# The bias of a recurrence: in its two tanh instructions, or in PSUM by three matmuls per chunk

**Trace summary.** One profiled execution on the slowest core, in us unless ns is written; L12 is line 12 of the kernel. 1 busy time (PEld: TensorE's weight loads), 2 busy tenths in 40 slices (PEclk: granted clock), 3 DMA queues, 4 the chain that ended last, 5 costly groups with the idle time before them and its releaser, 6 DMA issues.

```text
span 507.8 us, 13678 instructions
## 1 busy us (share of the span) xinstructions
PE 439.1 (86%) x4612; PEld 322.5 (64%) x4612; DVE 349.1 (69%) x1890; ACT 254.0 (50%) x1220; POOL 71.3 (14%) x53
## 2 busy tenths in 40 slices
PE   3579999999899987777998998998998998997765
PEld 1267787788655545666767767767767766665432
DVE  2777655556722485888788788788788788787441
ACT  2233433333145555555765765765765765643534
POOL 1755666665000000000000000000000000000000
PEclk9999999999899998555555555555555555555556
DMA  7100000000000000000000000000000000000000
GB/s 224 38 1 2 2 0 0 0 1 1 1 1 1 1 1 1 2 3 1 2 2 12 2 3 10 0 0 10 0 0 10 0 0 12 3 1 11 1 3 21
DMA packets 5948, 4.89 MB, mean 10 GB/s; under 512 B 2354, under 2 KB 5108, under 8 KB 5908
## 3 DMA queue, kind: packets, MB, share of 16 engines
q1 hardware_dynamic: 5188, 4.04, 2.7%
q10 hardware_dynamic: 720, 0.34, 0.2%
HBM read 3.33 MB, written 1.05 MB: 9 GB/s over the span
## 4 chain that ended last, share of the span: by engine, by line
PE 62%; DVE 25%; ACT 6%; issue 4%; DMA 1%; DVEq 0%; ACTq 0%
PE psum L599 7%; PE psum L570 5%; PE psum L561 5%; PE psum L451 4%; PE psum L588 4%; PE psum L491 3%; DVE hg_hi L1283 3%; PE psum L551 2%; PE psum L368 2%; PE psum L567 2%; PE psum L484 2%; PE psum L433 2%; PE psum L571 2%; PE psum L686 2%; DVE hg_lo L1287 2%
## 5 line engine op out<-in xcount | busy, mean ns | idle before, releaser
L567 PEld LDWEIGHTS psum<-hg_hi,w_lo 128*128 128x128 f16 x254 | 28.1, 111 | 52.4 <-DVE hg_hi L1283 47.1
L808 ACT ACTIVATE g_r<-psum 128x16 f32<-128x16 f32 x128 | 23.4, 183 | 72.9 <-PE psum L571 71.2
L567 PE MATMUL psum<-hg_hi,w_lo 128*128 128x16 f16 x254 | 42.8, 189 | 17.1 <-DVE hg_hi L1283 17.1
L599 PE MATMUL psum<-relu,w_d 128*64 128x256 f32 x128 | 43.8, 662 | 1.2 <-ACT relu L869 1.2
L1226 DVE TENSOR_TENSOR rh_hi<-g_r,hg 128x16 f16<-128x16 f32 x127 | 22.2, 174 | 32.2 <-ACT g_r L808 30.6
L828 ACT ACTIVATE add<-psum 128x16 f32<-128x16 f32 x128 | 23.7, 185 | 40.0 <-PE psum L571 37.8
L817 ACT ACTIVATE h_rnn<-psum,b_rnn 128x16 f32<-128x16 f32 x128 | 35.6, 278 | 10.6 <-PE psum L571 10.3
L570 PE MATMUL psum<-hg_lo,w_lo 128*128 128x16 f16 x254 | 36.9, 179 | 4.6
L1283 DVE TENSOR_TENSOR_SCAN hg_hi<-keep,add 128x32 f16<-128x32 f32 x128 | 28.6, 223 | 15.1 <-ACT add L828 11.9
L568 PE MATMUL psum<-hg_hi,w_hi 128*128 128x16 f16 x254 | 39.0, 174 | 0.0
L716 ACT ACTIVATE xx<-psum 128x256 f32<-128x256 f32 x42 | 16.1, 383 | 41.8 <-PE psum L369 41.6
(11 more groups left out here) (212 smaller groups left out, 1389.1 us busy)
## 6 DMA issues: line engine op xcount, KB each, us to landing
x_all<-in_x SPq DMA_DIRECT2D x4, 256.0 KB, 6.2
out_t<-x_all SPq DMA_DIRECT2D x8, 128.0 KB, 1.9
w_ff<-in_w_ff SPq DMA_DIRECT2D x1, 512.0 KB, 6.9
w_rec<-in_w_rec SPq DMA_DIRECT2D x1, 256.0 KB, 6.7
c_w<-in_c_w ACTq DMA_DIRECT2D x1, 192.0 KB, 5.3
w_qkv<-in_w_qkv SPq DMA_DIRECT2D x1, 192.0 KB, 5.2
w_gx<-in_w_gx SPq DMA_DIRECT2D x1, 192.0 KB
w_ax<-in_w_ax SPq DMA_DIRECT2D x1, 128.0 KB
```

The source lines that it names most:

```text
L567: pe.matmul(ps, w_lo[:, w, :], hi, start=False, stop=False, skip_group_check=True)
L599: mm = pe.matmul(bank[7][half:half + 64, 0:2 * CH], w2_d[:, kk, :], relu[:, kk, :], start=(kk < 2), stop=(kk >= NK - 2))
```

**Timings so far.**

| | us |
|---|---|
| median of three runs | 509.9 (509.25 to 510.09) |
| the profiled execution | 509.93 |
| its span in the trace | 507.8 |
| TensorE busy | 439.1 (86%) |
| VectorE busy | 349.1 (69%) |
| ScalarE busy | 254.0 (50%) |
| GpSimd busy | 71.3 (14%) |

**Computes.**

```python
def _L1_cond_ref(x, h0, Wx, Wh, b):          # the plain recurrence
    xW = jnp.einsum('ntd,dh->tnh', x, Wx) + b
    def step(prev_h, xw_t):
        next_h = jnp.tanh(xw_t + prev_h @ Wh)
        return (next_h, next_h)
    _, h = jax.lax.scan(step, h0, xW)
    return jnp.transpose(h, (1, 0, 2))
...
x = x + _L0_attn_ref(_L0_cond_ref(cond_1024, x), ...)
x = x + _L0_ffn_ref(_L0_cond2_ref(cond_1024, x, ...), ...)
x = x + _L1_attn_ref(_L1_cond_ref(x, cond_1024, L1_cond_Wx, L1_cond_Wh, L1_cond_b), ...)
x = x + _L1_ffn_ref(_L1_cond2_ref(x, cond_1024, ...), ...)   # _L1_cond2_ref is the gated recurrence
```

**Patch.** The bias of the plain recurrence is loaded as one row instead of one column and split on GpSimd into three bf16 rows that add up to it, during the first layer's attention. `rnn_in` then starts a chunk's PSUM region with three matmuls of one row (the bias part as the weights, ones as the moving operand) and adds the fp32 input product to it. The two tanh lose their bias operand. The load of the bias moves behind the other loads of its group.

```diff
-        b_rnn = sb("b_rnn", [128, 1])
+        b_rnn = sb("b_rnn", [1, 128])
+        b_rs = sb("b_rs", [1, 3, 128], BF16)
+        b_rr = sb("b_rr", [1, 128])
...
+            sp.dma_start(b_rnn[:, :], d["b_rnn"].rearrange("p o -> o p")).then_inc(ld_l1, 16)
...
+                if isinstance(c, int) and c == NCH - 2:
+                    pool.wait_ge(s_vtb, c + 2)
+                    pool.tensor_copy(b_rs[:, 0, :], b_rnn[:, :]).then_inc(split_b, 1)
+                    pool.wait_ge(split_b, 6)
+                    pool.tensor_tensor(b_rr[:, :], b_rnn[:, :], b_rs[:, 0, :], ALU.subtract).then_inc(split_b, 1)
+                    pool.wait_ge(split_b, 7)
+                    pool.tensor_copy(b_rs[:, 1, :], b_rr[:, :]).then_inc(split_b, 1)
+                    pool.wait_ge(split_b, 8)
+                    pool.tensor_tensor(b_rs[:, 2, :], b_rr[:, :], b_rs[:, 1, :], ALU.subtract).then_inc(split_b, 1)
...
-            pe.wait_ge(split_b, 5)
+            pe.wait_ge(split_b, 9)
...
             def rnn_in(k, par):
 
-                pe.matmul(bank[5][:, CH * par:CH * par + CH], w_rnn[:, :], x_all[:, bass.ds(k * CH, CH)],
-                          start=True, stop=False, skip_group_check=True)
+                ps = bank[5][:, CH * par:CH * par + CH]
+                for part in range(3):
+                    pe.matmul(ps, b_rs[:, part, :], ones_b[0:1, :], start=(part == 0), stop=False,
+                              skip_group_check=True)
+                pe.matmul(ps, w_rnn[:, :], x_all[:, bass.ds(k * CH, CH)], start=False, stop=False,
+                          skip_group_check=True)
...
-                        act.activation(h_rnn[:, par, j, :], ps, ACT.Tanh, bias=b_rnn[:, 0:1]).then_inc(r_h, 1)
-                        act.activation(r_hi[:, :], ps, ACT.Tanh, bias=b_rnn[:, 0:1]).then_inc(r_h16, 1)
+                        act.activation(h_rnn[:, par, j, :], ps, ACT.Tanh).then_inc(r_h, 1)
+                        act.activation(r_hi[:, :], ps, ACT.Tanh).then_inc(r_h16, 1)
```

More of the change, by code:

```diff
@@ L232, in _ @@
                              (w_out2[:, :], "w_out2"), (v_ri[:, :, :], "v_ri"), (h0_ri[:, :], "h0_ri"),
-                             (w_gx[:, :, :], "w_gx"), (b_gx[:, :, :], "b_gx"), (b_rnn[:, :], "b_rnn"), (w_q[:, :], "w_q"),
+                             (w_gx[:, :, :], "w_gx"), (b_gx[:, :, :], "b_gx"), (w_q[:, :], "w_q"),
                              (b_q[:, :], "b_q"), (w_in[:, :], "w_in"), (b_in[:, :], "b_in"), (w1[:, :], "w1"),
```

**Outcome.** Change in run time: +1.1%.

The kernel became slower: 515.45 us (513.82 to 515.94) against 509.57 us of the kernel before in the same runs, a ratio of 1.0114, with a 95% interval of 1.0093 to 1.0135. In the profiled executions the span grew from 507.8 to 513.9 us.

A forecast was written before the change was run, and what follows sets the result against it. The gated recurrence, its chain ending each step on TensorE, was taken to set the time from the fourth tick. Terms 4.5 + 0.5 - 1.5 = +3.5 us took 509.9 to about 513.4 us; predicted 513.3 us, range 510.4 to 515.6.

The forecast's parts named there:

- Where the cost falls: At gated tick ends, TensorE is last ready; work before the input matmul delays the next tick one for one, ticks 3 to 14.
- the rival in which half of the matmuls' price hides in waits: At tick ends, half of the new matmuls' 4.5 us hides; part of the about 507 us case; chance of faster 0.09.
- The price of the three matmuls: At 12 tick ends, three bias matmuls cost about 0.37 us, from 0.75 us for six like them; 4.5 us in all.
- The tanh, off the path in the ticks with the gated recurrence: In gated ticks, the tanh pair ending 0.15 to 0.2 us earlier gains nothing; the following tanh waits 0.16 us for TensorE.
- the rival in which VectorE's queue is pulled forward in every step: Earlier tanh gains 0.04 us in each of 104 gated steps, 4.2 us; part of about 507 us; chance of faster 0.09.
- The first three ticks: Input matmuls before the gated ticks add 0.5 us; the shorter tanh and sooner gelus take 1.5 us off.

**Why the prediction was right in its outcome, and which of its terms were off.**

The prediction was slower, 513.3 us with a range of 510.4 to 515.6; measured were 515.45 us. The main cause of the slowdown is the one it named: the three bias matmuls stand on TensorE's path at the start of 12 ticks. With the matmuls in place and the tanh given a bias operand again, a column of zeros, the kernel took 518.54 us, 9.3 us over the kernel before, and its trace shows 7.8 us of that at those 12 starts and 0.9 us in the three ticks ahead of them. Point by point:

- **Where the cost falls: right.** The prediction said that at a tick's start TensorE is the last to be ready, so what is put in front of the input product there delays the next tick one for one. The first sigmoid of a tick comes 0.63 us later after its predecessor into tick 4 and the odd ticks, 0.44 us into even ones from tick 6 on, and nothing changes by more than 0.02 us in the steps within ticks. The hiding differs because in those even ticks a relu on ScalarE held the sigmoid back by 0.19 us already before. So it was one for one but for these 0.19 us at five of the 12 starts; the rival in which half of the matmuls' price hides in waits did not happen.
- **The price of the three matmuls: mis-sized, 0.37 us said, 0.73 us measured.** This is the step that was off. (The 0.73 us are with an operand of the tanh in place; the 0.63 us above have the gain of the shorter tanh, 0.09 us, in them.) I took the 0.75 us from the first of six small bias matmuls of the gated recurrence to the next matmul and halved it, as if the six shared it equally. Most of the cost is fixed. With one bias matmul instead of three the stretch of TensorE work at a tick's start shrank by 0.22 us, so a pass is 0.11 us and three are 0.32; the other 0.41 us are paid once. With the bias parts padded to 128 rows of zeros, at the same type and columns, 0.30 us of it went, and the kernel took 511.88 us instead of 515.45. So 0.30 us is the price of a one-row operand between products of 128 rows: its weight load has 0.22 us of idle time in front instead of running under the product ahead, and the load behind it another 0.20 us (the two don't add up to the price, as the padded loads and matmuls too take time there). Why a load of one row isn't started under the product ahead stays open. The remaining 0.11 us lies between the two passes of the fp32 input product, 0.32 us apart behind the bf16 matmuls even with 128 rows and 0.21 us behind another fp32 product; other fp32 products behind fp16 ones of 128 rows have 0.36 us, so it goes with the type of the matmuls ahead, though no run changed that alone. The trace of before had the sign of a fixed part: behind the six matmuls the next weight load stood idle for 0.20 us,

```profile
335.74 0.55 PEld L551 LDWEIGHTS psum<-ones_b,b_s 2*128 2x128 bf16 x6
336.49 0.10 PEld L567 LDWEIGHTS psum<-rh_hi,w_lo 128*128 128x128 f16 x1 [0.20 <-issue]
```

  and that part does not halve when six become three. It was only a part: with 0.11 us a pass, that place gives 0.75 - 0.32 = 0.43 us for three, still well under 0.73. There the load in front shows no idle time in brackets and no fp32 product follows, so the place had other neighbours than the one that it was to price. The Trainium skill, TensorEngine Tiling (Array Packing), Key Properties, says that changing the tiling mode drains TensorE. The 0.30 us would fit that, but the runs show only one row against 128, and none shows whether a one-row operand is such a change.
- **The tanh, off the path in the ticks with the gated recurrence: right within a tick, wrong at its end.** The prediction gave its shortening no worth there. The sigmoid-to-sigmoid time of the steps within ticks did not move when the bias was left out altogether, matmuls and operand, so the rival in which VectorE's queue is pulled forward in every step did not happen. But at the end of a tick a copy on ScalarE follows the tanh, and TensorE waits for the copy; the shorter tanh takes 0.09 us off each of 13 tick starts, 1.2 us that the sum lacked. That run took 507.09 us, a ratio of 0.9929 to 0.9972 to the kernel before; with the matmuls in place and a column of zeros as operand, the 0.09 us were gone again. The tanh itself went from 277 to 190 ns; the Trainium skill, ScalarE: Activation LUTs, What ACT_TABLE_LOAD costs, gives about 93 ns for a per-partition operand, and the 87 ns of the trace agree.
- **The first three ticks: near.** The prediction added 0.5 us for the matmuls there and took 1.5 us off for the tanh. The matmuls alone cost 0.9 us, and leaving the bias out saved 1.3 us; both together saved 0.4 us.

With the measured terms the sum is 7.8 + 0.9 - 1.2 - 1.3 = 6.2 us; the span of the profiled execution grew by 6.1 us, and the median by 5.9 us. (The last ticks, which the change does not touch, differ by up to 1.0 us between the traced executions, and that is in these figures: they took 0.5 us less after than before.) That the range held the time is in part luck. From the 509.9 us that the prediction started from, the measured terms give 516.1 us, above its upper end of 515.6. The price of the matmuls was 3.3 us too low at the 12 starts; the 1.2 us missed at the tick ends took back part of it, and the kernel before measured 509.57 us beside the result.

**What to carry to other kernels.**

A short matmul of one row between full ones was priced here by the whole detour, 0.73 us for three, and not by its passes, 0.32 us: read the idle time of the weight loads on both sides at a place with the same kind of matmuls ahead and behind, and treat it as fixed when the count changes. Before taking work off an engine to put it on another, look at which of the two is ready last at that place: here 0.18 us of ScalarE time per step (22.8 us over 128 steps) was worth nothing within the ticks of the gated recurrence, and TensorE time at a tick's start was worth all of it but for 0.19 us in five of 12 ticks. The same trade with the parts padded to 128 rows lost only 0.57% (interval 0.33 to 0.82) instead of 1.14%.

**What the hardware showed that I had not expected.**

- Three bf16 matmuls of one row by 128 columns among products of 128 rows cost 0.30 us more than the same three padded with zeros to 128 rows, at the 1.2 GHz level.
- After the three bf16 matmuls the two passes of the fp32 product started 0.32 us apart even with 128 rows, and 0.21 us apart where another fp32 product preceded them; behind fp16 matmuls of 128 rows it was 0.36 us.
